# Attention and FFN of a transformer layer in one block: first FFN tiles' projection, norm and weight loads moved into the last head pair

**Profiler page.** The page is one execution under the profiler, slowest core; times in us unless marked ns, Lnnn a source line. Parts: engine busy times, 40 slices in busy tenths (PEclk is TensorE's granted clock), DMA queues, the critical chain, the costliest instruction groups (busy, mean ns, idle before and its releaser), DMA issues. The chain is left out here.

```text
span 4000.1 us, 59335 instructions; the slowest of 8 cores (3983.7 to 4000.1 us)
## 1 busy us (share of the span) xinstructions
PE 3831.5 (96%) x21504; PEld 1720.5 (43%) x21504; DVE 2286.9 (57%) x3211; ACT 1398.8 (35%) x1918; POOL 475.0 (12%) x316
## 2 busy tenths in 40 slices
PE   7999999999899999999999679999999999999998
PEld 4444444444354444444433134444444444444443
DVE  5444676764845477764679735545555554454444
ACT  2354434433335543355444212222222222222221
POOL 0110222211202113321122100000000000000000
PEclk9999999999899999999999789999999999999999
DMA  8232343420723335443345452222222222222211
GB/s 191 80 98 75 70 84 84 90 54 30 156 53 98 103 88 122 94 114 118 89 104 124 123 162 59 58 59 49 58 51 51 58 59 58 58 59 56 59 38 40
DMA packets 608208, 327.19 MB, mean 82 GB/s; under 512 B 509616, under 2 KB 567472, under 8 KB 607408
## 3 DMA queue, kind: packets, MB, share of 16 engines
q1 hardware_dynamic: 607920, 323.39, 33.6%
HBM read 193.30 MB, written 46.14 MB: 60 GB/s over the span
## 5 line engine op out<-in xcount | busy, mean ns | idle before, releaser
L782 DVE TENSOR_TENSOR acc<-acc,p 128x1024 f32<-128x1024 f32 x512 | 717.2, 1401 | 303.0 <-ACT p L708 233.4
L633 PE MATMUL psum<-p,vbuf 128*64 128x512 f32 x2560 | 635.4, 618 | 41.1 <-DVE rs L792 41.1
L708 ACT ACTIVATE p<-psum,negC 128x1024 f32<-128x1024 f32 x448 | 478.6, 1111 | 166.5 <-PE psum L608 108.9
L1029 PE MATMUL psum<-wg,xqT 128*128 128x512 fp8e4 x2048 | 485.5, 380 | 25.6 <-DMA xqT<-xq 25.5
L608 PE MATMUL psum<-q,k 64*128 64x512 bf16 x3840 | 481.1, 380 | 19.4 <-ACT p L715 8.2
L1029 PE MATMUL psum<-wu,xqT 128*128 128x512 fp8e4 x2048 | 484.5, 380 | 0.0
L1042 PE MATMUL psum<-wd,hqT 128*128 128x512 fp8e4 x2048 | 448.8, 380 | 7.4 <-DMA hqT<-hq 7.4
L1195 DVE TENSOR_TENSOR h<-psum,gts 128x512 f32<-128x512 f32 x256 | 176.8, 691 | 455.7 <-ACT gts L1077 237.0
L572 PE MATMUL psum<-wv,XT 128*128 128x256 bf16 x3072 | 355.5, 275 | 22.4 <-DMA XT<-xl 22.4
L1011 PE MATMUL psum<-wr,o 128*128 128x512 bf16 x1536 | 342.1, 383 | 28.7 <-DMA o<-otl_sc 21.6
L589 PE MATMUL psum<-XT,wk 128*128 128x512 bf16 x1536 | 345.6, 382 | 3.5 <-POOL wk L841 3.5
(11 more groups left out here) (98 smaller groups left out, 2957.5 us busy)
## 6 DMA issues: line engine op xcount, KB each, us to landing
pw<-Wg SPq DMA_DIRECT2D x64, 512.0 KB, 3.6
pw<-Wu SPq DMA_DIRECT2D x64, 512.0 KB, 3.9
pw<-Wd SPq DMA_DIRECT2D x64, 512.0 KB, 4.2
xs<-x SPq DMA_DIRECT2D x32, 512.0 KB, 4.2
z<-x SPq DMA_DIRECT2D x32, 512.0 KB, 4.7
y<-z SPq DMA_DIRECT2D x32, 512.0 KB, 2.6
wst<-Wv SPq DMA_DIRECT2D x16, 512.0 KB, 6.8
wst<-Wk SPq DMA_DIRECT2D x16, 512.0 KB, 6.7
```

Of the source, the lines that this page charges most:

```text
L633: ins = eng.matmul(k.bank[4 + n % 2][hp, :], vbuf[(u // 2) % 2][:, col:col + 64], ring[T % RING][:, h * 512:(h + 1) * 512], start=kc == 0, ...
L708: eng.activation(ring[T % RING], both, AF.Exp, bias=k.negC, scale=0.125).then_inc(t["exp"], 1)
L782: eng.tensor_tensor(a, a, ring[T % RING], ALU.add).then_inc(t["acc"], 1)
L1029: ins = eng.matmul(k.bank[2 * (ot % 2) + bk], xqT[i % 2][:, dh * 128:(dh + 1) * 128], w[:, (ot * DC + dh) * 512:(ot * DC + dh + 1) * 512], ...
```

**Old kernel.**

| what | value |
|---|---|
| time, median of 3 runs | 4004.3 us (4002.56 to 4005.61) |
| the profiled execution | 4001.62 us; span 4000.1 us on its slowest core |
| TensorE busy, matmuls | 3831.5 us (96%) |
| VectorE / ScalarE / GpSimd busy | 2286.9 us (57%) / 1398.8 us (35%) / 475.0 us (12%) |
| chain that ended last | 41% TensorE, all in the FFN lines (1029, 1042, 1011) |
| VectorE's three weight-preparation passes, 2150 to 2260 us (lines 262, 267, 271) | 11.4 + 11.6 + 9.2 us |
| VectorE, first FFN tile: first projection sum read to quantised tile written | 2305.78 to 2316.01 us |

**Computes.**

```python
# x: (16, 2048, 1024) f32; 16 heads of 64; INNER 4096
q, k, v = x @ Wq, x @ Wk, x @ Wv                  # per head
scores = q k^T / 8 - 50 * (key > query)
out = softmax(scores) @ v
x = layernorm(x + out @ Wr)
# act_quant: x scaled by 127/max|x| of its row, rounded; weight_quant: w / mean|w| rounded to -1, 0, 1
gate = silu(act_quant(x) @ weight_quant(Wg).T)
up   = act_quant(x) @ weight_quant(Wu).T
x = layernorm(x + act_quant(gate * up) @ weight_quant(Wd).T)
```

**Patch.** Both stages go into one block. One SBUF plan lays the FFN buffers over attention buffers that end before they are needed. In the last two units GpSimd splits Wr; in the last unit TensorE projects row tiles 0 and 1 in four half-width pieces (`W_AT`), VectorE and ScalarE normalise and quantise tile 0 (`LN_AT`), and the gate and up weights are loaded. The preparation of the FFN weights ends one unit earlier. The last query tile's sums and normalisation go behind the first gate and up products. In steps with projections the reciprocals and the multiplication of the ended query tile come ahead of the low halves. The rest of the diff is new indentation, engine arguments and the address plan.

```diff
+W_AT = {(8, 0): (0, 0), (10, 0): (0, 1), (15, 0): (1, 0), (17, 0): (1, 1)}
+LN_AT = {10: "a0", 11: "b0", 12: "c0", 14: "d0", 17: "a1"}
+WR_AT = {(14, 6): 0, (14, 9): 1, (14, 12): 2, (14, 15): 3,
+         (15, 0): 4, (15, 1): 5, (15, 3): 6, (15, 5): 7}
 def prep_steps(u, g):
-    if (u, g) == (6, 11) or (u, g) == (NU - 1, 19):
+    if (u, g) == (6, 11) or (u, g) == (NU - 2, 19):
         return 10 ** 6
...
-    return (2 if g % 3 == 0 else 1) if u >= 8 else 0
+    return 2 - g % 2 if 8 <= u < NU - 1 else 0
# SyncE, attention
+                    if (u, g) == (14, 4):
+                        f.load_wr(eng, q, 0)
+                        f.load_wr(eng, q, 1)
+                    if (u, g) in WR_AT and 0 < WR_AT[(u, g)] < 7:
+                        f.load_wr(eng, q, WR_AT[(u, g)] + 1)
...
+                if u == NU - 1:
+                    if g == 0:
+                        f.load(eng, q, 0)
+                        f.load(eng, q, 1)
+                    if g % 2:
+                        f.load_gu(eng, q, g // 2)
+                    if g == 19:
+                        f.ln1_sync(eng, q, 0)
+        f.load_down(eng, q)
         store(4 * NU - 2)
         store(4 * NU - 1)
# TensorE, attention: ahead of scores(u, 2 * g)
+                if u == NU - 1 and (g, 0) in W_AT:
+                    i, jt = W_AT[(g, 0)]
+                    q.wait_ge(*free[6 + jt])
+                    f.project_half(eng, q, i, jt)
+                    free[6 + jt] = (t["z"], 2 * i + jt + 1)
...
-        sums(4 * NU - 1)
+        q.wait_ge(t["exp"], 40 * NU)
+        f.tensor(eng, q, lambda: sums(4 * NU - 1))
# ScalarE, end of a step
+                if u == NU - 1 and LN_AT.get(g) == "b0":
+                    f.square1(eng, q, 0)
+                if u == NU - 1 and LN_AT.get(g) == "c0":
+                    f.sqrt1(eng, q, 0)
# VectorE, a step
+                m = ended2(u, g)
+                early = m >= 0 and len(PROJ[(u, g)]) > 0
+                if early:
+                    normalise(m)      # four reciprocals, multiply
                 for i in range(len(PROJ[(u, g)]) + 1):
...
                         low(PROJ[(u, g)][i], 7 - i % 2)
-                m = ended2(u, g)
                 add(40 * u + 2 * g)
-                if m >= 0:
+                if m >= 0 and not early:
                     reciprocal(m, 0)
                     reciprocal(m, 1)
...
+                if u == NU - 1 and g in LN_AT:
+                    if LN_AT[g] == "a0":
+                        for i in range(2):
+                            q.wait_ge(t[f"pst{i}"], 16 * 48)
+                    f.parts[LN_AT[g][0]](eng, q, int(LN_AT[g][1]))
# GpSimd, end of a step
+                if (u, g) in WR_AT:
+                    f.split_wr(eng, q, WR_AT[(u, g)])
# FFN
     def steps(load, proj, gate_up, down):
-        load(0)
-        load(1)
-        proj(0)
-        proj(1)
-        load(2)
-        ln1(0)
         for i in range(NT + 1):
...
+    def load_wr(eng, q, c):
+        q.wait_ge(t["wsplit"], 2 * len(SLICES) - 8)
+        q.wait_ge(t["wrsplit"], 2 * (c - 1))
+        eng.dma_start(out=m.wst[c % 2], in_=k.w_in["r"][c * 128:(c + 1) * 128, :]
+                      ).then_inc(t[f"wr{c % 2}"], 16)
+    def project_half(eng, q, i, jt):
+        q.wait_ge(t[f"o{i % 2}"], 32)
+        for ph, (o, w) in enumerate(((0, 0), (0, 1), (1, 0))):
+            for dvc in range(DC):
+                q.wait_ge(t["wrsplit"], 2 * dvc + 2)
+                ins = eng.matmul(k.bank[6 + jt],
+                                 ob[o][i % 2][:, dvc * 128:(dvc + 1) * 128],
+                                 wr[dvc][w][:, jt * 512:(jt + 1) * 512],
+                                 start=ph == 0 and dvc == 0,
+                                 stop=ph == 2 and dvc == DC - 1)
+        ins.then_inc(t["wrp"], 1)
+    def split_wr(eng, q, c):
...
+        eng.tensor_copy(wr[c][0], m.wst[c % 2]).then_inc(t["wrsplit"], 1)
+        q.wait_ge(t["wrsplit"], 2 * c + 1)
+        eng.tensor_tensor(wr[c][1], m.wst[c % 2], wr[c][0], ALU.subtract
+                          ).then_inc(t["wrsplit"], 1)
# gate_up on TensorE (sums), ScalarE (copy), VectorE (normalise)
+                if n == 1:
+                    last_sums()
# down on TensorE
+            q.wait_ge(t["onf"], 4 * NU)
```

More of the change, by code:

```diff
@@ L395, in prep_steps, with memory @@
         return 1 if (0, 8) <= (u, g) < (6, 11) else 0
-    return (2 if g % 3 == 0 else 1) if u >= 8 else 0
-def attention(k):
-    nc, t = k.nc, k.t
+    return 2 - g % 2 if 8 <= u < NU - 1 else 0
+def memory(k):
+    nc = k.nc
+    m = Kern()
     with ExitStack() as es:
@@ L411, in attention @@
[L411 to L417, removed]
+        m.wg = sb("wg8", [128, OTILE * DC * 512], FP8)
@@ new lines, in memory @@
+        m.wu = sb("wu8", [128, OTILE * DC * 512], FP8)
+        m.wr = [[sb(f"wr{c}{i}", [128, D], BF16) for i in range(2)]
+                for c in range(DC)]
+        m.ob = [[sb(f"o{i}{b}", [128, D], BF16) for b in range(2)] for i in range(2)]
+        m.zr = [sb(f"z{i}", [128, D], F32) for i in range(4)]
+        m.xqT = [sb(f"xqT{i}", [128, D], BF16, is_transpose_dest=True)
+                 for i in range(2)]
+        m.xq = sb("xq", [128, D], BF16)
+        m.ub = sb("ub", [128, D], F32)
@@ new lines, in memory @@
+        m.junk = sb("junk", [128, D], BF16)
+        m.gts = sb("gts", [128, 2 * 512], F32)
+        m.zr.append(sb("z4", [128, D], F32))
+        col = sb("columns", [128, 168], F32)
+        m.cg, m.cu, m.cd = [col[:, 32 * i:32 * i + 32] for i in range(3)]
+        m.pmax, m.s1, m.s2, m.sq_ = (col[:, 96:104], col[:, 104:116], col[:, 116:128],
+                                     col[:, 128:136])
+        m.wd = sb("wd8", [128, OC * D], FP8)
+        m.h = sb("h", [128, INNER], F32)
+        m.hq = sb("hq", [128, INNER], BF16)
@@ new lines, in memory, with sb @@
+        m.hqT = sb("hqT", [128, INNER], BF16, is_transpose_dest=True)
+    with ExitStack() as es:
+        def sb(name, shape, dtype, **kw):
+            return es.enter_context(nc.sbuf_tensor(name, shape, dtype, **kw)).ap()
+        m.XT = [sb(f"XT{i}", [128, TC * D], BF16, is_transpose_dest=True)
+                for i in range(2)]
+        m.vbuf = [sb("vbuf0", [128, KC * 256], F32)]
+        m.QB = [[sb(f"q0{i}", [128, S], BF16) for i in range(2)]]
+        m.KB = [[sb(f"k0{i}", [128, S], BF16) for i in range(2)]]
+        m.wv = [sb(f"wv{i}", [128, DC * 256], BF16) for i in range(2)]
+        m.wk = [sb(f"wk{i}", [128, D], BF16) for i in range(2)]
+        m.wq = [sb(f"wq{i}", [128, D], BF16) for i in range(2)]
+        m.wst = [sb(f"wst{i}", [128, 1024], F32) for i in range(2)]
@@ new lines, in memory @@
+        col = sb("pcolumns", [128, 168], F32)
+        m.p["acc"], m.p["bc"] = col[:, 0:34], col[:, 40:168]
+        m.vbuf.append(sb("vbuf1", [128, KC * 256], F32))
+        m.QB.append([sb(f"q1{i}", [128, S], BF16) for i in range(2)])
+        m.KB.append([sb(f"k1{i}", [128, S], BF16) for i in range(2)])
+        m.ring = [sb(f"p{i}", [128, 1024], F32) for i in range(RING)]
+        m.acc = [sb(f"acc{i}", [128, 1024], F32) for i in range(2)]
+        m.rs = sb("rs", [128, 512], F32)
+        m.ogh = [sb(f"ogh{i}", [128, 512], BF16) for i in range(2)]
@@ L457, in x_ready @@
[L457 to L553, removed]
@@ L865, in attention @@
-        with nc.Block() as blk:
-            blk.sync(sync_body)
-            blk.tensor(tensor_body)
-            blk.scalar(scalar_body)
-            blk.vector(vector_body)
-            blk.gpsimd(pool_body)
-def ffn(k):
-    nc, t = k.nc, k.t
+            n = 4 * u + qt
+            q.wait_ge(t["vevac"], 16 * (u // 2) + (16 if u % 8 else kc + 1))
+            if kc == 0:
+                q.wait_ge(t["onf"], n - 1)
+            q.wait_ge(t["exp"], T + 1)
+            for h in range(2):
+                hp = slice(64 * h, 64 * h + 64)
+                col = kc * 256 + (u % 2) * 128 + h * 64
+                ins = eng.matmul(k.bank[4 + n % 2][hp, :],
+                                 vbuf[(u // 2) % 2][:, col:col + 64],
+                                 ring[T % RING][:, h * 512:(h + 1) * 512],
+                                 start=kc == 0, stop=kc == 4 * qt + 3)
@@ new lines, in av, with sums @@
+            ins.then_inc(t["av"], 1)
+        def sums(n):
+            u, qt = divmod(n, 4)
+            q.wait_ge(t["acc"], acc_no(40 * u + TILE0[qt + 1] - 1))
+            q.wait_ge(*free[6])
+            q.wait_ge(t["fill"], 7)
+            for h in range(2):
+                ins = eng.matmul(k.bank[6][64 * h:64 * h + 64, :], k.ones_f,
+                                 acc[n % 2][:, h * 512:(h + 1) * 512],
+                                 start=True, stop=True)
+            ins.then_inc(t["sum"], 1)
+            free[6] = (t["sumsb"], n + 1)
@@ new lines, in tensor_body @@
+        for u in range(NU):
+            for g in range(20):
+                for i, item in enumerate(PROJ[(u, g)]):
+                    project(item, 7 - i % 2)
```

(379 more changed lines are left out.)

968 lines of the change are left out of this document (332 added, 636 removed).

**Estimate beforehand.** TensorE was taken to bound nearly the whole kernel, so only its idle stretches could give time. The terms were summed as 4004 - 82 - 15 + 12 = 3915 us; the prediction was 3917 us, range 3895 to 3942.

**Effect.** The kernel now needs 3.0% less time.

The changed kernel takes 3883.35 us (median of 4 runs, 3881.52 to 3884.36) against 4003.43 us before (4 runs, 4001.96 to 4005.61): 120.1 us less, ratio 0.9699, 95% interval 0.9682 to 0.9716.

The account below looks back on a forecast made before the run.

Parts of the forecast that it names:

- the seam: Between last attention product and first gate product: the 87.3 us stretch goes, the last unit grows about 5, net 82 gained.
- the reciprocals' order: Attention product's wait for the normalised tile, 41.1 us, 8.0 in the last unit: half the other 33 goes, 15 us gained.
- denser weight preparation: Unit before last, VectorE busy 97.75 of 110 us: some 5 us more work plus GpSimd's Wr splits may cost 8 us.
- the first down product: In the FFN, the start of the first down product may cost 4 us.
- about 5 was expected: Last unit: with projections added, TensorE at 111 us; unit lasts 107 to 116 us, about 5 us more than before.
- a stretch of 107 us: Last unit before the change: lasts about 107 us, TensorE busy 89.87 and VectorE 101.23.
- VectorE set the last unit's pace: Last unit: VectorE, busy 101.23 us, paces it before; the change drops it to near 80 and TensorE, at 111, takes over.

**Why the prediction was wrong: the seam was sized right, the reciprocals' order was not.**

The forecast was 3917 us: 82 us gained where attention and FFN meet, 15 us from the reciprocals ahead of the low halves, 12 us lost to denser weight preparation, the split of Wr and the first down product. Added up, 4004 - 82 - 15 + 12 is 3919 us and not the 3915 that was written, a slip of 4 us. Measured was 3883.35 us. A unit is one head pair of one sequence; there are 16, 0 to 15.

**The main cause of the gain** is that the first FFN tiles' loads, projection and norm went under the last head pair. With only the reciprocals' order undone, so with this and the weight preparation's new spread left, the kernel took 3930.9 us (mean of 3928.4 and 3933.4), 72 us below the kernel before. With only the reciprocals' order changed it took 3954.5 us, 49 us below. Both shares together, 121 us, are the whole change's 120. No run took the parts of the 72 us (one block, moved projections and norm, early weight loads, the preparation's earlier end) away singly; the trace shows where they lie.

**The seam was sized right in sum, in part by luck.** Between the last attention product and the first gate product lay 87.29 us in which TensorE was busy for 28.42; after the change nothing lies there. The work came back in the last unit, 93.97 to 105.83 us, +11.9 where about 5 was expected. The forecast took a stretch of 107 us for that unit, which begins 12 us before it, and let TensorE run there without a gap; in fact the unit lasts TensorE's busy 95.91 us and 9.9 us of waits. The unit before it grew by 2.6 us where 8 was allowed, but the reciprocals' new order helps there too: with only the order changed that unit took 113.47 us, so the denser preparation and the split of Wr cost it 118.36 - 113.47 = 4.9 us (6.2 in the mean of the eight cores). The FFN behind lost nothing (1656.82 to 1655.80) where 4 was allowed. Taken together the forecast had -70 us for seam and costs, and the kernel with the order undone gained 72: what the last unit cost more, the FFN and the unit before it cost less.

That VectorE set the last unit's pace, that the weight preparation's leaving made room and that TensorE takes over agrees with the traces: VectorE was busy 89.21 of 93.97 us there and waited 0.7 us for ScalarE's exponentials; now it is busy 83.39 of 105.83 us, although it does the first norm, and waits 16.2 us for them. TensorE isn't full: of its 9.9 us of waits 4.2 are the one wait for a normalised tile that the new order doesn't touch, because that unit has no projections.

**The step that failed is the size of the reciprocals' order.** The forecast took the wait of the attention product for the normalised tile, 41.1 us in all, less 8.0 in the last unit, and counted half of the other 33 us, 15 us. With the order alone undone the changed kernel took 47 us more. Units 2 to 13 became 43.8 us shorter (46.8 in the mean of the eight cores): their wait fell from 30.8 to 0.8 us, and more went than the wait. TensorE's wait for the normalised tile in these units (total us, times, longest us), before and then in the changed kernel:

```profile
PE psum L633 <- DVE rs L792: 30.8, 12, 6.1
```

```profile
PE psum L692 <- DVE rs L859: 0.8, 1, 0.8
```

Two readings of the kernel before would have shown it.

First, how much earlier the tile can be ready. ScalarE's copy of the tile's softmax sums, which the reciprocals start from, and VectorE in unit 3 of the kernel before (start, duration, instruction; the idle time ahead of it and what ended it in brackets):

```profile
524.58 0.60 ACT L690 ACTIVATE rs<-psum 128x512 f32<-128x512 f32 x1 [1.22 <-PE psum L645]
```

```profile
530.56 0.69 DVE L765 SCALAR_TENSOR_TENSOR k<-psum,k 128x512 bf16<-128x512 f32 x1 [0.43 <-ACT k L684]
535.74 0.69 DVE L765 SCALAR_TENSOR_TENSOR q<-psum,q 128x512 bf16<-128x512 f32 x1 [4.49 <-ACT q L684]
536.35 1.75 DVE L788 RECIPROCAL rs<-rs 128x128 f32<-128x128 f32 x2
538.02 1.23 DVE L777 TENSOR_TENSOR acc<-p 128x1024 f32<-128x1024 f32 x1
539.17 1.76 DVE L788 RECIPROCAL rs<-rs 128x128 f32<-128x128 f32 x2
541.03 0.69 DVE L792 TENSOR_TENSOR rs<-psum,rs 128x512 f32<-128x512 f32 x1
```

Ahead of the low half of Q (the second bf16 part of the projected queries) VectorE sits idle for 4.49 us, until ScalarE has copied a projection that TensorE has only just finished. The reciprocals and the multiplication take 1.75 + 1.76 + 0.69 = 4.2 us and need nothing of that, since the sums have lain ready from 525.18 us on; so they fit into the hole. In the changed kernel they run ahead of both low halves (two of the four reciprocals lie before the first line here):

```profile
530.15 1.71 DVE L855 RECIPROCAL rs<-rs 128x128 f32<-128x128 f32 x2
531.96 0.69 DVE L859 TENSOR_TENSOR rs<-psum,rs 128x512 f32<-128x512 f32 x1
532.57 0.68 DVE L832 SCALAR_TENSOR_TENSOR k<-psum,k 128x512 bf16<-128x512 f32 x1
533.92 0.69 DVE L832 SCALAR_TENSOR_TENSOR q<-psum,q 128x512 bf16<-128x512 f32 x1 [0.67 <-ACT q L748]
```

The tile is ready at 532.65 us and TensorE starts the product at 537.73, 5.1 us later: the wait doesn't shrink by half, it goes. The low half of Q still starts 0.1 us after ScalarE's copy, and its hole shrinks from 4.49 to 0.67 us. The low half of K now starts 3.9 us after its copy instead of 0.1, but no product waits for it here. With the reciprocals in one piece behind the low halves the wait was 1.05 us instead of 2.25, and the kernel took 3908.5 us: putting them in one piece is worth some 22 us of the 47 that undoing the order costs, putting them ahead of the low halves the other 25.

Second, what a wait costs beside its own length. TensorE in the kernel before, around the same place, and then the windows of the wait and of the eight products behind it (start:end, length, busy time of the engines, TensorE first; the granted clock is third from the end):

```profile
538.15 1.47 PE L608 MATMUL psum<-q,k 64*128 64x512 bf16 x12
541.87 3.18 PE L633 MATMUL psum<-p,vbuf 128*64 128x512 f32 x8 [2.25 <-DVE rs L792]
544.77 1.59 PE L645 MATMUL psum<-acc,ones_f 128*64 128x512 f32 x4
```

```profile
539.62:541.87 2.25, 0.00 (x1) 0.03 (x1) 2.15 (x4) 1.57 (x2) 0.00 (x0) 1.00 0.00 0
541.87:545.05 3.18, 3.18 (x10) 1.27 (x12) 3.07 (x3) 0.00 (x0) 2.99 (x3) 0.59 0.18 44
```

Behind 2.25 us of idle time the products take 3.18 us instead of 1.94, at a granted clock of 0.59: most of them at 1.2 GHz instead of 2.4. That follows 7 of the 11 waits of 2.25 us in units 2 to 13 of this core (42 of 88 on the eight cores). The page "TensorE: Matmul & The Clock Gate" of the Trainium skill says (section "What's actually happening") that the throttled state is the default and activity releases it; this trace agrees as far as it goes: from 548.00 to 552.00 us, with TensorE busy without a gap since the wait, the granted clock is 1.00 again. The lower clock shows in the lengths of units: 2, 4 and 8, where it stayed up, became 2.3 to 2.4 us shorter, about the wait; 3, 5, 9, 10 and 12, where it fell, 3.7 to 4.0 us. In the other four other waits change as well: 6 and 11, where it fell too, became 6.2 and 4.6 us shorter, 7, whose wait was 6.12 us, 6.2, and 13, where it stayed up, 0.7. In the windows of units 2 to 13, TensorE's busy time for the same products falls from 1618.02 to 1603.49 us, and its idle time (window less busy) from 46.28 to 17.02. So 29.3 us of the 43.8 are idle time and 14.5 a shorter run of the same work, with the mean granted clock going from 0.99 to 1.00 (33.0 and 13.9 in the mean of the eight cores). The forecast had no term for the second.

**What to carry to other kernels.**

Before halving a wait by feel, look at the engine that ends it: if it sits idle ahead of the work in question for longer than that work takes, and the inputs are there, moving the work into the hole can remove the wait whole; here 4.2 us of work went into a hole of 4.49 us. A wait of TensorE that recurs in every unit costs its length and, where the granted clock falls behind it, the slower products after it; read both from the trace. And work of a next stage can go under a stage that another engine paces, if that engine's load falls at the same time; here 87.3 us went for 11.9 us more in the last unit and some 5 in the one before.

**What was not expected of the hardware.**

A wait of TensorE of 2.25 us was followed by a lower granted clock in 7 of 11 cases on the slowest core of the kernel before (3 to 7 of 11 on each of the eight). One of 1.05 us was followed by one in none of 12, on every core, in the kernel with the reciprocals in one piece behind the low halves (1.94 us for the eight products each time).

VectorE's additions stretched while GpSimd worked, in unit 14 of the changed kernel, where GpSimd now also splits Wr. GpSimd, VectorE and then TensorE there:

```profile
2082.47 2.13 POOL L1320 TENSOR_TENSOR wr<-wst,wr 128x1024 bf16<-128x1024 f32 x1
```

```profile
2082.55 3.14 DVE L849 TENSOR_TENSOR acc<-acc,p 128x1024 f32<-128x1024 f32 x1
2085.86 1.22 DVE L849 TENSOR_TENSOR acc<-acc,p 128x1024 f32<-128x1024 f32 x1 [0.17 <-DVE acc L849]
```

```profile
2087.34 1.63 PE L704 MATMUL psum<-acc,ones_f 128*64 128x512 f32 x4 [3.03 <-DVE acc L849]
```

Each of the 392 additions of this line that ran while GpSimd stood idle took at most 1.23 us on this core; this one took 3.14 when it was issued 0.08 us after a GpSimd subtraction of 2.13 us, on the other seven cores the same one 3.13 to 3.14, and TensorE's sums waited 3.03 us for the additions. The page "SBUF — State Buffer" of the Trainium skill (section "Who interferes with whom") states that a VectorE instruction with two SBUF inputs contends with a GpSimd instruction that reads SBUF, through a shared read interface; the 1.92 us more agree with a wait for most of the subtraction. Unit 14 took 118.36 us, against 113.47 with only the reciprocals' order changed: 4.9 us for the denser preparation and the Wr split together. No run took the split away to price it alone.
